# A two-layer graph kernel: the high and low halves of h made per tile on ScalarE and VectorE instead of by long GpSimd instructions

### What does this kernel compute?

```python
h = relu(layernorm(x))                                    # x: 3327 x 512
hh = (h @ W).reshape(N, 4, 128)
scores = attn_s.T[:, :, None] + attn_n.T[:, None, :]      # attn = sum(hh * a) per head
scores = scores * adj; scores = where(scores >= 0, scores, 0.2 * scores)
att = softmax(where(adj > 0, scores, -9e15))
x = x + einsum('ij,jhf->ihf' per head, att, hh)           # layer 0

h = relu(layernorm(x))
keep = adj & (cumsum(adj, axis=1) <= 64)
xj = leaky_relu((keep @ h / cnt) @ W_nb.T + b_nb)
xi = leaky_relu(h @ W_line.T + b_line)
x = x + xi + where(cnt > 0, xj, 0)                        # layer 1
```

### What does the change do?

The GpSimd instructions of M16 are gone. ScalarE makes one 128x129 high half per instruction, with Kj as its per-partition scale, and VectorE one low half per instruction as h*Kj - high; each is placed between the steps of the rounds. In round (0, 0) both halves are made just ahead of their step. In the rounds of heads 0 (second half) to 2, one low half of the next head is made after every second step, and ScalarE makes the high halves before and after its normalisations. The loops of the rounds are written out on VectorE, and on ScalarE in round (0, 0). TensorE waits for a count of low halves.

```diff
--- before.py
+++ after.py
@@ -240,14 +240,16 @@
 
         H_SLOT = [H] + list(range(1, H))
 
-        def kh_part(h, i0, i1):
-
-            t = slots[:, H_SLOT[h], :, :].rearrange("p (s i) f -> p s i f", s=2)[:, :, i0:i1, :]
-            m = M16[h % 2].rearrange("p (s i) a f -> p s i a f", s=2)[:, :, i0:i1]
-            k = Kj[:, h, :].rearrange("p (s i) -> p s i", s=2)[:, :, i0:i1].unsqueeze(3).to_broadcast([P, 2, i1 - i0, FA])
-            return t, m[:, :, :, 0, :], m[:, :, :, 1, :], k
-
-        KH0 = [0, 3, 8, Q]
+        def kh_part(h, L):
+
+            return slots[:, H_SLOT[h], L, :], M16[h % 2][:, L, 0, :], M16[h % 2][:, L, 1, :], Kj[:, h, L:L + 1]
+
+        def kh_at(h, L):
+
+            return h * NT + (L % Q * 2 + L // Q if h == 0 else L) + 1
+
+        def kh_order(n):
+            return n // 2 + n % 2 * Q
 
         def tile_of(a, L):
 
@@ -300,10 +302,6 @@
         s_hiw = sem("word_highs_done")
         s_rem = sem("word_rests_done")
         s_low = sem("word_lows_done")
-        s_t0 = sem("first_kh_done")
-        s_mh0 = sem("first_kh_high_done")
-        s_ml0 = sem("first_kh_low_done")
-        s_t = sem("kh_done")
         s_mh = sem("kh_high_done")
         s_ml = sem("kh_low_done")
         s_rb = sem("r_rows_broadcast")
@@ -566,35 +564,13 @@
               .then_inc(s_topa, 1)
             pool.wait_ge(s_topa, 1)
 
-            def kh(h, i0, i1):
-                t, _, _, k = kh_part(h, i0, i1)
-                nc.gpsimd.tensor_tensor(t, t, k, ALU.mult).then_inc(s_t, 1)
-
-            def kh_low(h, i0, i1, piece):
-                t, m_hi, m_lo, _ = kh_part(h, i0, i1)
-                pool.wait_ge(s_mh, piece + 1)
-                nc.gpsimd.tensor_tensor(m_lo, t, m_hi, ALU.subtract).then_inc(s_ml, 1)
-
-            pool.wait_ge(s_ks, 1)
-            kh(0, KH0[1], KH0[2])
-            kh(0, KH0[2], KH0[3])
-            kh_low(0, KH0[1], KH0[2], 0)
-            kh_low(0, KH0[2], KH0[3], 1)
-            kh(1, 0, Q)
-            pool.wait_ge(s_t, 3)
             for g, (c0, c1) in enumerate(HC):
                 pool.wait_ge(s_cast, UNITS - 3 + g)
                 nc.gpsimd.memset(adj_i[P - 32:P, c0:c1], 0).then_inc(s_apad, 1)
                 pool.wait_ge(s_apad, g + 1)
-            kh_low(1, 0, Q, 2)
             pool.wait_ge(s_ctop, 1)
             nc.gpsimd.partition_all_reduce(topa[:, H:H + 1], top[:, H:H + 1], P, bass.bass_isa.ReduceOp.max) \
               .then_inc(s_ctopa, 1)
-
-            kh(2, 0, Q)
-            kh_low(2, 0, Q, 3)
-            kh(3, 0, Q)
-            kh_low(3, 0, Q, 4)
 
             def add_x(i, s):
                 pool.wait_ge(s_x2[s], loaded(i, s))
@@ -705,13 +681,17 @@
             nc.scalar.activation(hmean[:, FH:C], ps[:, 2, 0:C - FH], ACT.Copy, scale=1.0 / (XS * WS))
             nc.scalar.activation(hmean[:, 0:FH], ps[:, 2, C - FH:C], ACT.Copy, scale=1.0 / (XS * WS)).then_inc(s_hmc, 1)
 
-            def kh_high(h, i0, i1, taken, of, to):
-                t, m_hi, _, _ = kh_part(h, i0, i1)
-                act.wait_ge(of, taken)
-                nc.scalar.activation(m_hi, t, ACT.Copy).then_inc(to, 1)
-
+            def kh_high(h, L):
+                t, m_hi, _, k = kh_part(h, L)
+                if h == 1:
+                    act.wait_ge(s_ml, kh_at(0, L))
+                nc.scalar.activation(m_hi, t, ACT.Copy, scale=k).then_inc(s_mh, 1)
+
+            AHEAD = 4
             act.wait_ge(s_g, UNITS_A)
-            kh_high(0, KH0[0], KH0[1], 1, s_t0, s_mh0)
+            act.wait_ge(s_ks, 1)
+            for n in range(AHEAD):
+                kh_high(0, kh_order(n))
             for b in range(NRB):
                 act.wait_ge(s_rb, b + 1)
                 n = min(C, CW - b * C)
@@ -737,24 +717,25 @@
 
             act.wait_ge(s_rt, 1)
             nc.scalar.activation(r_T, ps[0:H * NT, 1, 0:P], ACT.Copy).then_inc(s_rtc, 1)
-            for s in range(2):
-                cast(0, s, 1, adj8_b)
-                kh_high(0, KH0[1 + s], KH0[2 + s], s + 1, s_t, s_mh)
-            with act.Fori(1, Q - 1) as i:
+            for i in range(Q):
                 for s in range(2):
                     cast(i, s, 1, adj8_b)
-            for s in range(2):
-                cast(Q - 1, s, 1, adj8_b)
-            act.wait_ge(s_ml, 2)
-            kh_high(1, 0, Q, 3, s_t, s_mh)
+                    if i * 2 + s + AHEAD < NT:
+                        kh_high(0, kh_order(i * 2 + s + AHEAD))
+            for L in range(Q):
+                kh_high(1, L)
             all_banks(0, 0)
-            all_banks(0, 1)
+            for L in range(Q, NT):
+                kh_high(1, L)
             for h in range(1, H - 1):
-
+                all_banks(h - 1, 1)
                 act.wait_ge(s_pe, 2 * h * NT)
-                kh_high(h + 1, 0, Q, h + 3, s_t, s_mh)
-                for c in range(2):
-                    all_banks(h, c)
+                for L in range(Q):
+                    kh_high(h + 1, L)
+                all_banks(h, 0)
+                for L in range(Q, NT):
+                    kh_high(h + 1, L)
+            all_banks(H - 2, 1)
             for c in range(2):
                 if c == 1:
                     all_banks(H - 1, 0)
@@ -921,11 +902,11 @@
                                            op1=ALU.add).then_inc(s_rem, 1)
             dve.wait_ge(s_rem, 1)
             nc.vector.tensor_scalar(words_lo, flat_rest, VS, None, ALU.mult).then_inc(s_low, 1)
-            dve.wait_ge(s_ks, 1)
-            t, m_hi, m_lo, k = kh_part(0, KH0[0], KH0[1])
-            nc.vector.tensor_tensor(t, t, k, ALU.mult).then_inc(s_t0, 1)
-            dve.wait_ge(s_mh0, 1)
-            nc.vector.tensor_tensor(m_lo, t, m_hi, ALU.subtract).then_inc(s_ml0, 1)
+            def kh_low(h, L):
+                t, m_hi, m_lo, k = kh_part(h, L)
+                dve.wait_ge(s_mh, kh_at(h, L))
+                nc.vector.scalar_tensor_tensor(out=m_lo, in0=t, scalar=k, in1=m_hi, op0=ALU.mult,
+                                               op1=ALU.subtract).then_inc(s_ml, 1)
 
             def p_step(h, c, i, s, first=False):
                 step = h * (2 * NT) + i * 2 + (c * NT + s)
@@ -1003,40 +984,35 @@
                 nc.vector.memset(spare[:, :], 0.0)
                 variance(i, s, LN_A, lambda i, s: tile_of(slots, i + s * Q))
 
-            def last_head_round(c):
-
-                for t in range(2 * LATE, NT):
-                    p_step(H - 1, c, t // 2, t % 2)
-                    g = w_row_at(c, t - 1)
-                    if g is not None:
-                        w_low(g)
-                    if c == 1 and t == NT - 4:
-                        x1_variance(0, 0)
-
-            def round_(h, c, before, with_adj=False, until=Q):
+            def round_(h, c, before, with_adj=False, with_w=False):
 
                 if with_adj:
                     dve.wait_ge(s_rbc, NRB)
                 else:
                     dve.wait_ge(s_R[c], h * HALVES + c * HALVES)
-                p_step(h, c, 0, 0, first=with_adj)
-                if before is not None:
-                    denominators(*before)
-                p_step(h, c, 0, 1, first=with_adj)
-                if with_adj:
-                    copy_half(0, 0, 1, UNITS_A, s_g, s_gev)
-                for s in range(2):
-                    p_step(h, c, 1, s)
-                    if with_adj:
-                        copy_half(*prv(1, s), 1, UNITS_A, s_g, s_gev)
-                with dve.Fori(2, until) as i:
+                for i in range(Q):
                     for s in range(2):
-                        p_step(h, c, i, s)
+                        t = i * 2 + s
                         if with_adj:
+                            kh_low(0, i + s * Q)
+                        p_step(h, c, i, s, first=with_adj and i == 0)
+                        if t == 0 and before is not None:
+                            denominators(*before)
+                        if with_adj and t:
                             copy_half(*prv(i, s), 1, UNITS_A, s_g, s_gev)
+                        if s == 1 and h < H - 1 and not with_adj:
+                            kh_low(h + 1, i + c * Q)
+                        if with_w:
+                            g = w_row_at(c, t - 1)
+                            if g is not None:
+                                w_low(g)
+                            if c == 1 and t == NT - 4:
+                                x1_variance(0, 0)
                 if with_adj:
                     copy_half(Q - 1, 1, 1, UNITS_A, s_g, s_gev)
                     counts()
+                    for L in range(Q):
+                        kh_low(1, L)
                     dve.wait_ge(s_gev, UNITS)
                     dve.wait_ge(s_cn, 6)
 
@@ -1050,10 +1026,8 @@
             for h in range(1, H - 1):
                 round_(h, 0, (h - 1, 1))
                 round_(h, 1, (h, 0))
-            round_(H - 1, 0, (H - 2, 1), until=LATE)
-            last_head_round(0)
-            round_(H - 1, 1, (H - 1, 0), until=LATE)
-            last_head_round(1)
```

(16 more changed lines are left out.)

### What does the profiler show before the change?

How to read it: one execution, slowest core, us unless ns; L and a number is a source line. 1 busy time by engine, 2 the same in 40 slices (tenths; PEclk the granted TensorE clock), 3 DMA queues, 4 the chain that set the end, 5 groups by cost and what they waited for, 6 DMA issues and landing times.

```text
span 1170.2 us, 27658 instructions
## 1 busy us (share of the span) xinstructions
PE 1085.6 (93%) x11386; PEld 778.6 (67%) x11386; DVE 770.9 (66%) x1010; ACT 237.4 (20%) x411; POOL 162.1 (14%) x107
## 2 busy tenths in 40 slices
PE   7999788589799998999898997999999999999998
PEld 5555688589789997999898994444444444444443
DVE  6897887678978888888688688999942121211212
ACT  6887544400201002010102002333320000000000
POOL 2332610320400002000000002444420000000000
PEclk8999989899899998999999999999999999999999
DMA  6888467500000000000000002222221111111111
GB/s 228 286 288 270 136 237 269 186 1 0 31 0 30 1 29 2 0 30 0 30 0 28 1 1 82 90 89 88 74 73 36 55 45 46 54 36 54 36 54 36
DMA packets 30395, 88.76 MB, mean 76 GB/s; under 512 B 3232, under 2 KB 5392, under 8 KB 30347
## 3 DMA queue, kind: packets, MB, share of 16 engines
q1 hardware_dynamic: 26603, 81.23, 20.8%
q10 hardware_dynamic: 3744, 6.82, 1.5%
HBM read 74.36 MB, written 13.68 MB: 75 GB/s over the span
## 4 chain that ended last, share of the span: by engine, by line
PE 66%; DVE 16%; DMA 7%; issue 5%; ACT 3%; DVEq 1%; POOL 0%; SPq 0%; ACTq 0%; POOLq 0%
PE ps L1384 25%; PE ps L1272 13%; PE ps L1270 13%; PE ps L1273 12%; DMA slots<-in_adj_dram 4%; DMA aux<-in_x_dram 3%; DVE work L934 3%; DVE stats L819 2%; DVE gap L828 2%; DVE slots L1000 2%; ACT aux L663 1%; DVE work L1109 1%; DVE slots L1101 1%; ACT slots L726 1%; DVE both L824 1%
## 5 line engine op out<-in xcount | busy, mean ns | idle before, releaser
L934 DVE SCALAR_TENSOR_TENSOR work<-work,words,adjT 128x1664 f32<-128x1664 f32 x208 | 438.8, 2112 | 104.1 <-PE ps L1273 101.1
L1384 PE MATMUL ps<-slots,adjT 128*128 128x512 f16 x1352 | 294.6, 379 | 0.0
L1270 PE MATMUL ps<-work 128*128 (+1 forms) x1352 | 250.6, 225 | 23.4 <-DVE work L934 22.8
L1270 PE MATMUL ps<-slots,work 128*128 (+1 forms) x1352 | 246.7, 223 | 20.0 <-DVE work L934 10.1
L1272 PE MATMUL ps<-work 128*128 (+1 forms) x1352 | 248.5, 228 | 0.0
L1273 PE MATMUL ps<-work 128*128 (+1 forms) x1352 | 247.7, 224 | 0.0
L1272 PE MATMUL ps<-slots,work 128*128 (+1 forms) x1352 | 244.7, 227 | 0.0
L1273 PE MATMUL ps<-slots,work 128*128 (+1 forms) x1352 | 244.2, 222 | 0.0
L1384 PEld LDWEIGHTS ps<-slots,adjT 128*128 128x128 fp8e4 x1352 | 130.0, 96 | 164.5
L1144 DVE SCALAR_TENSOR_TENSOR work<-ps,rcnt,work 128x512 f32<-128x512 f32 x26 | 19.5, 751 | 232.2 <-PE ps L1384 232.2
L1270 PEld LDWEIGHTS ps<-work 128*128 128x128 bf16 x1352 | 135.8, 100 | 29.6 <-issue 25.5
(11 more groups left out here) (142 smaller groups left out, 1156.9 us busy)
## 6 DMA issues: line engine op xcount, KB each, us to landing
slots<-in_adj_dram SPq DMA_DIRECT2D x25, 896.0 KB, 4.6
slots<-in_adj_dram SPq DMA_DIRECT2D x25, 767.5 KB, 5.0
z_rows<-work ACTq DMA_DIRECT2D x26, 256.0 KB, 2.0
work<-z_rows SPq DMA_DIRECT2D x26, 256.0 KB, 2.7
aux<-in_x_dram SPq DMA_DIRECT2D x25, 256.0 KB, 3.7
work<-in_x_dram SPq DMA_DIRECT2D x25, 256.0 KB, 2.8
out_dram<-work SPq DMA_DIRECT2D x25, 256.0 KB, 2.1
work<-r_rows SPq DMA_DIRECT2D x7, 832.0 KB, 4.3
```

The costliest lines, as they stand in the source:

```text
L934: nc.vector.scalar_tensor_tensor(out=Pt[:, s, :], in0=R[:, c, :], scalar=words[:, 1, h, ds(i + s * Q, 1)], in1=adjT[:, ds(i, 1), c * CW:(c ...
L1270: nc.tensor.matmul(acc(c, m), p_hi, high, start=(fst and m % TPB == 0), stop=False, skip_group_check=True)
L1384: ins = nc.tensor.matmul(ps[:, s, :], edges, y16[:, 0:H, j // 2 + j % 2 * Q, part, :], start=(j == 0 and part == 0), stop=(j == NT - 1 and ...
```

### How long did it take before?

| | |
|---|---|
| median of 3 runs | 1171.2 us (1171.0 to 1177.39) |
| profiled execution, its own time | 1172.07 us |
| its span, granted clock | 1170.2 us, 0.971 |
| TensorE busy | 1085.6 us (93%) |
| VectorE busy | 770.9 us (66%) |
| ScalarE busy | 237.4 us (20%) |
| GpSimd busy | 162.1 us (14%) |
| the eight rounds, first and last L934 start | 126.8 to 704.8 us |
| L934, min / median / max of 208 | 1939 / 1953 / 7683 ns |
| GpSimd L571 and L576 on a whole head | 7092 and 6341 ns mean |
| VectorE scalar_tensor_tensor on 128x104 f32 (L906) | 0.27 us |
| ScalarE casts (L663) of the last adjacency tiles start | 204.85, 207.79, 214.50, 217.50 us |

### What did the forecast say?

TensorE was taken as the limit in the rounds, at 0.061 us a matmul, except where long GpSimd instructions starve it. The terms summed as 1171.2 - 24 - 3 - 4 + 6 = 1146 us, 8 times in 10 between 1137 and 1159 us.

### What happened to the run time?

Change in run time: -3.3%.

The changed kernel takes 1135.2 us (1132.84 to 1136.41, 4 runs) against 1172.3 us before (4 runs): ratio 0.9673, 95% interval 0.9639 to 0.9707. It is faster by 3.3%, 37 us, where 1146 us (25 us less) was forecast, with a range whose lower end was 1137 us. The profiled executions have spans of 1134.6 and 1170.2 us.

The account below looks back on a forecast made before the run.

Parts of the forecast that it names:

- The three rounds beside long GpSimd instructions: Rounds where long GpSimd instructions stretch VectorE's L934 and starve TensorE: 425 missing matmuls in four disturbed stretches, 24 us gained.
- the 0.60 us that VectorE waits for TensorE: In the rounds' steps: one added low half of about 0.27 us per two steps fits into this wait.
- The stall at the rounds' starts: First high half stands behind 13 normalisations, 3.47 us; TensorE starves some 1.6 us in four rounds, 6 us added.
- The low halves in the steady part: Between steps on VectorE: one of about 0.27 us per two steps, fitting into its wait for TensorE.
- Round (0, 0) and its end: Inside the round 4 us come back; at its end 5.8 us gained less 13 low halves, 3 us net.
- ScalarE's second cast waiting behind GpSimd's pieces for head 0: Inside round (0, 0), paced by the adjacency stream at about 6.6 us a pair: the cast's late start comes back, 4 us.
- The way to the other side: Low halves, through ScalarE waits and the handshake, delay each of 65 pairs by 0.5 us, 32 us; ending about 1178 us.

### Why the forecast had the main cause right and still came out 11 us too high

The main cause of the gain: the long GpSimd instructions shut VectorE out for their whole length while it makes the blocks of weights that TensorE waits for. With VectorE's loops written out and GpSimd left as it was, the kernel took 1166.1 us; with those same GpSimd instructions merely cut into pieces of one tile it took 1133.5 us, 32.5 us less, though GpSimd was then busy for longer. The change, which takes those instructions away, writes the loops out and adds short instructions elsewhere, took 1135.2 us, from 1172.3.

Point by point, with the terms of the forecast and what the traces measured for each:

- **The three rounds beside long GpSimd instructions, 24 us forecast, 27.6 us measured.** The rounds (0, 1), (1, 0) and (2, 0) took 69.68, 73.05 and 67.87 us with long instructions and VectorE's loops written out, and 61.73, 60.63 and 60.63 us with no GpSimd instructions and the low halves a pair later, so that no stall was left at their starts. (The numbers in brackets are head and half; a round has 13 pairs of steps.) The mechanism was right, the size a little low: the forecast counted missing matmuls in four windows of 25 us and took off 2 us for a round's start. A window cut by the clock face is a poor measure; the distance between the same event of two rounds would have given 70.94 - 62.05, 74.24 - 62.05 and 69.87 - 62.05 us, 28.9 together, from the trace before alone, 62.05 us being the length of the two undisturbed rounds there. Those 28.9 include the clock: after a stretch without a block TensorE was granted 0.50 of full speed (1.2 GHz) and made 21 or 22 matmuls in 2 us instead of 33, for about 5 us behind one of the long instructions.
- **VectorE's loops written out, nothing forecast, 9.3 us measured in the trace and 7 us in the time.** This is the step that failed. The forecast read the 0.60 us that VectorE waits for TensorE as room, and did not cost the written-out loops at all, though the description of the change names them. Without these 7 to 9 us the change would have come out at an estimated 1142 to 1145 us, inside the range. The two engines hand each other blocks in both directions: TensorE releases a buffer, VectorE fills it in 1.95 us, and TensorE starts 0.16 us later. In that circle a delay on VectorE between the release and the block can lengthen the pair of steps: a block started 0.15 to 0.17 us after TensorE's release with the loop and 0.02 us after it without. With the loop a pair took 4.78 us, without it 4.65 us, in every quiet stretch, also where nothing else was changed. With the loop put back in two rounds of the changed kernel their pairs took 4.78 and 4.77 us again.
- **The stall at the rounds' starts, 6 us forecast, 8.5 us measured.** VectorE waited 1.84 us for the first high half behind 13 normalisations, 3.47 us together. The stall was foreseen, at 1.6 us in each of four rounds; these lost 1.9 us each. The forecast left out round (0, 1) as one where TensorE is late anyway, and it too lost 0.9 us. With the low halves one pair of steps later these five rounds were 8.5 us shorter together and the kernel took 1129.4 us instead of 1135.2.
- **The low halves in the steady part, free as forecast.** One takes 0.35 us, not the 0.27 us assumed, and stands in front of every other block; the pairs are 4.65 us with it and without it. It is made before TensorE releases the block: VectorE waits another 0.15 us behind it.
- **Round (0, 0) and its end, 7 us forecast, 8.4 us measured** (104.0 to 95.6 us from the first block to the reciprocal). The sum was near, the mechanism of the larger part was not. The forecast gave 4 us to ScalarE's second cast waiting behind GpSimd's pieces for head 0. With those pieces kept, the loops written out and only the instructions of heads 1 to 3 cut short, the round took 96.3 us against 104.2 us with the loops alone, so nearly all of the gain came from the long multiplication and subtraction for head 1. At its end 5.9 us came back (6.04 to 0.18 us) and 3.51 us of low halves were added, where the forecast had 0.2 us for each of the 13: 2.4 us net instead of 3.

Sum of the profiled executions, in us: -27.6 for GpSimd in the rounds, -9.3 for the loops, +8.5 for the starts, -8.4 for round (0, 0), -1.0 beyond these in the rest, nearly all of it in round (3, 0), whose length scatters, +2.0 ahead of the first block (1.7 of it in work that the change does not touch) and +0.3 behind: -35.5 us, beside a measured 1170.2 - 1134.6 = 35.6 us.

The way to the other side that the forecast named, a delay of 0.5 us a pair by the low halves, did not occur; the pairs got shorter.

The Trainium skill states in "SBUF — State Buffer", under "Who interferes with whom", that VectorE and GpSimd share a pair of SBUF ports as an exclusive lock, and that a VectorE instruction with two SBUF inputs contends with a GpSimd instruction that reads SBUF, not with one that only writes. The traces agree: the block of weights, both of whose tensor inputs lie in SBUF, stretched from 1.95 to 7.68 us beside a GpSimd subtraction of 6.35 us that had started 0.4 us earlier, and stayed at 1.95 us beside a memset of 1.37 us. The Trainium skill also says, in "SBUF — State Buffer" under "SBUF: two separate sides", that whichever starts first holds the pair for its whole instruction; that fits the pieces, which lengthened a block by at most 0.2 us and were held back themselves when they started beside one, for about 2.06 us instead of 0.4. That a shared port and not something else in the memory is behind it was not tried apart here.

### What carries over to other kernels?

- Look at what the longest instance of a group does, not at its mean (here 7683 ns against a median of 1953 ns). Where GpSimd reads SBUF beside a VectorE instruction with two SBUF inputs that another engine waits for, what counts is the length of each GpSimd instruction; cutting them up, with the work left on GpSimd, came out level with moving the work (1133.5 against 1135.2 us, VectorE's loops written out in both).
- Idle time on an engine is no free room when it and the bottleneck release each other's buffers in turn. Compare the end of its instruction with the first start on the other side: where the gap is as small as 0.16 us, what the engine does between the other's release and its own instruction, a loop's register instructions too, can be on the path (0.13 us a pair here). What it finishes before the release is free, as the 0.35 us low half was.
- To price a disturbance, measure between the same event of a disturbed and a quiet round, and put work that hangs on a third engine where that engine has already finished: making the low halves one pair of steps later was worth 5.8 us.

### What did the runs show of the hardware beyond the expected?

- 26 short GpSimd subtractions beside the blocks lengthened each block by 0.19 us (1.95 to 2.14 us), short multiplications by 0.09 us, and a pair of steps beside them took about 4.8 instead of 4.65 us. One long subtraction of the same content, 6.34 or 6.35 us, delayed a block by 5.7 us, and in the stretch looked at was followed by some 5 us of work at half the clock.
- The short GpSimd instructions took 0.40 us each where VectorE left them alone and about 2.06 us where they started beside one of its blocks of 1.95 us.
- A VectorE instruction on 128x26 elements with one tensor input in SBUF was held up as well, 6.04 us beside a GpSimd subtraction that had started 0.3 us earlier and 0.18 us without it, while copies from PSUM beside GpSimd's multiplications and subtractions kept their 0.55 to 0.61 us.
- A loop on VectorE of two blocks a turn cost 0.13 us a turn against the same instructions written out; a block started 0.15 to 0.17 us after the semaphore update that released it with the loop, and 0.02 us after it without.
